# A bank of its own for the last weighted sum, a later exponential, and head 2 divided on VectorE, in a two-layer graph attention kernel

**Profile.** How to read it: one execution, slowest core, us unless ns; L and a number is a source line. 1 busy time by engine, 2 the same in 40 slices (tenths; PEclk the granted TensorE clock), 3 DMA queues, 4 the chain that set the end, 5 groups by cost and what they waited for, 6 DMA issues and landing times.

```text
span 239.0 us, 7320 instructions; the slowest of 8 cores (236.1 to 239.0 us)
## 1 busy us (share of the span) xinstructions
PE 205.2 (86%) x3010; PEld 178.7 (75%) x3010; DVE 199.1 (83%) x473; ACT 182.0 (76%) x283; POOL 47.3 (20%) x77
## 2 busy tenths in 40 slices
PE   8698999999879999979989999699999979899000
PEld 8355779898559999979857887577789979899000
DVE  2789898967989989999988799975799899897860
ACT  2679699767469999988898896456599999786260
POOL 2313565424600000000043344713000000000000
PEclk9979999999999999999999999979999999999755
DMA  5999204103980000202000000020200000000023
GB/s 135 264 313 342 98 3 125 51 4 110 326 266 7 3 3 3 90 3 90 4 1 3 0 3 0 0 90 1 90 3 0 7 0 3 3 4 5 0 94 90
DMA packets 7522, 15.76 MB, mean 66 GB/s; under 512 B 795, under 2 KB 3132, under 8 KB 7228
## 3 DMA queue, kind: packets, MB, share of 16 engines
q1 hardware_dynamic: 7068, 14.98, 20.1%
q10 hardware_dynamic: 416, 0.27, 0.4%
HBM read 13.15 MB, written 2.10 MB: 64 GB/s over the span
## 4 chain that ended last, share of the span: by engine, by line
DVE 31%; ACT 26%; PE 12%; issue 10%; DVEq 8%; ACTq 4%; DMA 3%; POOLq 2%; POOL 2%; SPq 0%
ACT alpha L829 11%; PE ps L1049 5%; DVE weights L1480 5%; DMA x_cols<-in_xT_halves 3%; DVE alpha L1267 2%; DVE gated_lo L1295 2%; DVE weights L1475 2%; DVE edge L1240 2%; ACT edge L650 2%; PE ps L1160 2%; PE ps L1076 1%; ACTq L705 1%; DVE prod_full L1485 1%; DVE weights L1344 1%; ACT ps L622 1%
## 5 line engine op out<-in xcount | busy, mean ns | idle before, releaser
L1160 PE MATMUL ps<-step_rhs,weights 128*128 128x130 f16 x1024 | 82.6, 219 | 4.1 <-DVE weights L1480 4.0
L1160 PEld LDWEIGHTS ps<-step_rhs,weights 128*128 128x128 f16 x1024 | 63.4, 97 | 5.3 <-DVE weights L1480 2.9
L1164 PE MATMUL ps<-edge_rhs,edge 128*128 128x65 f16 x768 | 67.3, 193 | 0.0
L829 ACT ACTIVATE alpha<-weights,dst_steep 128x1024 bf16<-128x1024 f32 x58 | 62.3, 1136 | 3.4 <-DVE weights L1480 2.8
L1164 PEld LDWEIGHTS ps<-edge_rhs,edge 128*128 128x128 f16 x768 | 58.8, 97 | 0.0
L1049 PE MATMUL ps<-x_parts,weights 128*128 128x256 f16 x384 | 46.2, 279 | 2.0 <-DVE weights L1344 1.1
L1049 PEld LDWEIGHTS ps<-x_parts,weights 128*128 128x128 f16 x384 | 37.6, 100 | 7.6 <-issue 1.4
L1480 DVE TENSOR_TENSOR weights<-alpha,edge 128x1024 f16<-128x1024 bf16 x58 | 38.3, 685 | 1.2 <-ACT alpha L829 0.9
L526 POOL TENSOR_TENSOR values<-alpha,values 128x896 f16<-128x896 f32 (+6 forms) x14 | 16.5, 1180 | 82.5 <-ACT alpha L638 70.1
L1006 PE MATMUL ps<-cols_hi,gated_hi 128*128 128x512 f16 (+3 forms) x44 | 11.0, 333 | 3.3 <-ACT gated_hi L666 2.0
L1267 DVE TENSOR_TENSOR alpha<-alpha,ps 128x896 f32<-128x896 f32 (+7 forms) x15 | 10.8, 718 | 3.0 <-ACT ps L622 3.0
(11 more groups left out here) (201 smaller groups left out, 381.0 us busy)
## 6 DMA issues: line engine op xcount, KB each, us to landing
adj_cols<-in_adjT SPq DMA_DIRECT2D x9, 512.0 KB, 7.7
adj_cols<-in_adjT_halves SPq DMA_DIRECT2D x6, 512.0 KB, 12.3
x_cols<-in_xT_halves SPq DMA_DIRECT2D x4, 512.0 KB, 5.4
x_rows<-in_x_tiles SPq DMA_DIRECT2D x2, 1024.0 KB, 10.6
out<-prod_leak SPq DMA_DIRECT2D x2, 512.0 KB, 3.3
out<-x_rows SPq DMA_DIRECT2D x3, 256.0 KB, 2.3
adj_cols<-in_adjT_halves SPq DMA_DIRECT2D x2, 256.0 KB, 10.6
W_ext<-in_W SPq DMA_DIRECT2D x1, 256.0 KB, 13.2
```

Source lines behind the costliest of these rows:

```text
L829: nc.scalar.activation(above[:, k % RING, :], src_all[:, h, :], ACT.Relu, bias=dst_steep[:, t, h:h + 1], scale=STEEP).then_inc(above_ready, 1)
L1160: last = nc.tensor.matmul(bank[:, at:at + 2 * F1], step[:, n % STEPS, own], step_rhs[:, part, j, h, :], start=(h >= 1 and i % 3 == 0 and j ...
L1164: last = nc.tensor.matmul(bank[:, at + F1:at + 2 * F1], edge[:, j, own], edge_rhs[:, part, j, h, :], start=False, stop=(j == RT - 1 and pa ...
```

**Old kernel.**

| | us |
|---|---|
| three timed runs, median (lowest to highest) | 240.06 (239.92 to 241.4) |
| the profiled execution's own time | 240.79 |
| its span on the slowest core, core 2 | 239.0 |
| spans of the eight cores | 236.1 to 239.0 |
| busy: TensorE / its weight loads / VectorE / ScalarE / GpSimd | 205.2 / 178.7 / 199.1 / 182.0 / 47.3 |

**Computes.**

```python
# layer 0, per batch: 1024 nodes, 256 features; adj holds only 0 and 1 here
e0    = leaky(einsum('bid,bjd->bij', x * a0, x))            # 0.2 for negative
alpha = sigmoid(where(adj == 1, e0, -max))
x     = layernorm(x + einsum('bij,bjd->bid', alpha, x) + bias)
# layer 1: H = 4 heads of F = 64
Wh    = (x @ W).reshape(B, N, H, F)
e     = leaky_relu(e_src[:, :, None] + e_dst[:, None], 0.2)  # per head, from Wh
alpha = softmax(where(A > 0, e, -1e9), axis=2)
x     = layernorm(x + elu(einsum('bijh,bjhf->bihf', alpha, Wh)).reshape(B, N, H * F))
```

**Patch.** In batch 1 the last weighted sum follows the one before it, ahead of the transposes of x1 rows 2 and 3; in both batches it has bank 3 of its own and waits for the last `leak` in place of a sum being taken. ScalarE does the old batch's exponential behind `squash` of t=4 in place of t=3, and VectorE's wait for it moves into `take_sum(0)`, behind the statistics of row 0. For head 2 of the last batch VectorE divides, ScalarE does one exponential of the whole head, and VectorE the relu and the addition; the sixteen activations of `grow_late` go. Of the last eight rows VectorE normalises 0, 4, 5, 6 in place of 0, 4, 5 and ScalarE waits for row 6 before its store; the copy of the flag moves ahead of the second `invert_roots`.

```diff
-BY_VECTOR = ((0,), (4, 5))
+BY_VECTOR = ((0,), (4, 5, 6))
+        def sum_bank(t):
+            return 3 if t == RT - 1 else 6 + t % 2
...
-                    if t == 3:
+                    if t == 4:
                         finish_last(0)
-                    elif t == 2:
+                    if t in (2, 3):
                         pass
...
-                def grow_late():
-                    act.wait_ge(late_inverted, 1)
-                    for t in range(RT):
-                        last = nc.scalar.activation(closing_out[:, t, H - 2, :], attended[:, t, H - 2, 0:F], ACT.Relu,
-                                                    scale=inv_sum[:, t, H - 2:H - 1])
-                    last.then_inc(late_relu, 1)
-                    for t in range(RT):
-                        last = nc.scalar.activation(closing_exp[:, t, H - 2, :], attended[:, t, H - 2, 0:F], ACT.Exp,
-                                                    scale=inv_sum[:, t, H - 2:H - 1])
-                    last.then_inc(closing_grown, 1)
...
                 if closing(b):
-                    grow_late()
+                    grow_closing(H - 2)
                     grow_closing(H - 1)
...
-                normalise_closing(1, range(3 * RT // 4, RT))
+                normalise_closing(1, (RT - 1,))
+                act.wait_ge(closing_low_ready, 4)
                 act.drain()
...
-                    if t >= 2:
+                    if t == RT - 1:
+                        pe.wait_ge(leaked, b * RT + RT - 1)
+                    elif t >= 2:
                         pe.wait_ge(sum_taken, b * RT + t - 1)
-                    total = ps[:, 6 + t % 2, 0:D]
+                    total = ps[:, sum_bank(t), 0:D]
...
-                    if s == 2 and later(b) or s >= 3:
+                    if s == 2 and later(b) or s >= 3 and not (s == RT + 1 and later(b)):
                         add_up(s - 2)
                     if s == RT:
+                        if later(b):
+                            add_up(RT - 1)
                         turn_x1(2)
                         turn_x1(3)
...
-                    add_last(t)
+                    if t:
+                        add_last(t)
                     if t + 1 < RT:
                         finish_last(("relu", t + 1))
                     dve.drain()
                     nc.vector.bn_stats(stats[:, t, :], x1_rows[:, t, :])
+                    if t == 0:
+                        finish_last(("begin", 0))
+                        add_last(0)
+                        dve.drain()
                     stats_last(t)
...
-                    if s == 3:
-                        finish_last(("begin", 0))
...
                 if closing(b):
+                    dve.drain()
+                    nc.vector.tensor_tensor(attended[:, :, H - 2, 0:F], attended[:, :, H - 2, 0:F],
+                                            inv_sum[:, :, H - 2:H - 1].to_broadcast([P, RT, F]), ALU.mult).then_inc(closing_divided, 1)
                     add_closing(1)
-                    finish_late()
+                    relu_closing(H - 2)
+                    dve.drain()
+                    add_closing(H - 2)
                     dve.drain()
                     for t in range(RT):
                         nc.vector.bn_stats(closing_stats[:, t, 0, :], x_rows[:, t, 0:(H - 1) * F])
...
                 normalise_rows(BY_VECTOR[0])
+                dve.wait_ge(beyond_summed, 1)
+                nc.vector.tensor_copy(flag_sb[:], ps[0:1, 0, 0:1])
                 invert_roots(1)
                 normalise_rows(BY_VECTOR[1])
```

More of the change, by code:

```diff
@@ L336, in fast_path @@
         closing_grown = sem("closing_grown")
-        late_inverted = sem("late_inverted")
-        late_relu = sem("late_relu")
         closing_root = sem("closing_root")
@@ L1352, in free_sum @@
                     dve.wait_ge(summed, b * RT + t + 1)
-                    nc.vector.scalar_tensor_tensor(x1_rows[:, t, :], ps[:, 6 + t % 2, 0:D], 0.5, x_rows[:, t, :],
+                    nc.vector.scalar_tensor_tensor(x1_rows[:, t, :], ps[:, sum_bank(t), 0:D], 0.5, x_rows[:, t, :],
                                                    ALU.mult, ALU.add).then_inc(sum_taken, 1)
@@ L1608, in invert @@
                 if closing(b) and h == H - 2:
-                    last.then_inc(late_inverted, 1)
+                    pass
                 elif h == H - 1 and not closing(b):
@@ L1664, in add_closing @@
                 nc.vector.scalar_tensor_tensor(own, closing_exp[:, :, h, :], 1.0, own, ALU.min, ALU.add)
[L1667 to L1673, removed]
             def finish_closing(h):
@@ L1723, in _ @@
             close()
-            dve.wait_ge(beyond_summed, 1)
-            nc.vector.tensor_copy(flag_sb[:], ps[0:1, 0, 0:1])
 def general_path(nc, x, xT, adj, gates, bias, W, a_src, a_dst, out, flag_sb, fast_stored):
```

**Effect.** New time over old: 0.9902, so faster.

| | before | after |
|---|---|---|
| timed runs, median (lowest to highest), us | 240.18 (239.92 to 241.4) | 238.06 (237.86 to 238.58) |
| ratio, 95% interval | | 0.9902 (0.988 to 0.9924) |
| the profiled execution's own time / its span on core 2, us | 240.79 / 239.0 | 238.02 / 235.8 |
| spans of the eight cores, us | 236.1 to 239.0 | 234.4 to 235.8 |

The times of the two kernels side by side, cut at marks that both traces have. Each entry is the difference of two start times in the timeline; "mask 4" is VectorE's masking of the transposed triangle of t=3, "mask 5" that of t=4.

The account below looks back on a forecast made before the run. VectorE was taken to bound layer 0's first place; all gains counted as on the path: 0.6 + 1.4 + 0.5 + 0.1 = 2.6 us, less some 0.1, gives 2.5 us and 237.6 us, range 236.3 to 239.3.

Parts of the forecast that it names:

- The likeliest outcome: Whole kernel: faster by over 1%, chance 0.52, against 0.44 for within 1% and 0.04 for slower.
- its new place: Layer 0, batch 1: last weighted sum ahead of the transposes ends about 155, removing VectorE's whole 1.36 us wait; counted 1.4 us.
- The failed step: the exponential: Layer 0, batch 1: exponential behind t=4's squash brings squash and leak about 0.8 us sooner; counted 0.6 us.
- 0.1 us for drains: Whole kernel: some 0.1 us taken by new order and drains, subtracted from the 2.6 us sum.
- The division of head 2: Ending: four VectorE passes of 0.69 us replace ScalarE's sixteen activations, ending near 219.8 instead of 220.3; 0.5 us.
- The last normalisation: End: ScalarE drops one of four normalisations, 0.5 us, but stores follow without a gap, so counted 0.1 us.
- The way to a slower kernel: TensorE's clock falls among the value products and stays low into attention, costing 5 us, for 242.5 us; slower's chance 0.04.

**Why the forecast held, and where its steps failed.**

The forecast of 237.6 us, in 236.3 to 239.3, holds the measured 238.06 us; a gain of 2.5 us was predicted and 2.1 came. The likeliest outcome, faster by over 1%, is left open by a ratio of 0.9902 (0.988 to 0.9924). The sum came out close partly by luck: a gain that nobody counted stood in for one that was given back.

**Main cause: the clock of TensorE behind a hole.** The largest part of the gain, 0.94 of 2.1 us, came from the last weighted sum, which no longer runs at TensorE's lower clock. The sum was to gain 1.4 us by its new place, because TensorE idled between the last two sums and came back at a lower clock. That is what happened, but only where the clock fell. Before, TensorE idled 2.2 us between the two sums on all eight cores; in the profiled execution the sum behind the hole took 4.1 to 4.45 us on five cores and 2.78 us on three. The five gained 1.35 to 1.47 us from the change, the three 0.0. With the sum put back in its old place and bank alone, three of eight cores showed about 4 us and the kernel took 239.0 us, 0.94 us more. With the old place and the hole filled by products of ones, all eight cores showed 2.78 us. Over all profiled executions with the hole, 12 of 24 cores fell to the lower clock; of those without it, 0 of 40. What the forecast missed is that the 1.36 us for which VectorE waited for this sum was all clock: at full clock the late sum ends just as VectorE is ready for it. The forecast took the price from the slowest core of one execution; by the medians of the timed runs the place is worth 0.94 us. The bank of its own gave nothing: with the new place but the old bank the sum took 2.78 us on all eight cores and the kernel 238.02 us. The Trainium skill (TensorE: Matmul & The Clock Gate, "What's actually happening") says that throttled is the default and that activity releases it; the filled hole agrees, with useless products as the activity.

**The failed step: the exponential.** Its move on ScalarE was to give 0.6 us, since VectorE waited 1.47 us for a squash that stood behind it. The wait did fall, to 0.65 us, and VectorE came 0.65 us sooner to its next masking of a transposed triangle. Then it was given back whole: VectorE's first normalisation of x1, ahead of schedule, started in the same moment as a GpSimd subtraction and took 1.07 us in place of 0.38 on all eight cores. The forecast followed the waits and not what the earlier VectorE would run into. That the collision was the cause is shown by moving the first two normalisations to where GpSimd idles: they took 0.41 us, the gain held to the last sum and the kernel took 237.1 us, 1.0 us less than the changed one. With the exponential put back, the stretch from the squash of t=3 to the masking behind the collision took 12.8 us, as in the changed kernel. The Trainium skill (SBUF — State Buffer, "Who interferes with whom") says that VectorE's `tensor_scalar` in a two-port mode and GpSimd share a pair of ports as an exclusive lock, and that whoever issues first holds it for the whole instruction; the trace agrees so far as GpSimd kept its 0.92 us and the normalisation, a `tensor_scalar`, ended at 140.89 us behind GpSimd's 140.74, but no row shows the mode of the instruction or which of the two came first.

**Not counted: two holes of VectorE.** Two idle times of 0.43 and 0.45 us for which the profile names no releaser, one in each batch, are gone, 0.35 us each, because the change put one more drain into VectorE's program. The kernel before with nothing but that drain lost both holes and took 239.74 us against 240.45, 0.7 us less by the medians (ratio 0.9977, 0.9959 to 0.9995); with the exponential and its drain put back they returned, and the time rose by 0.4 us. The forecast charged 0.1 us for drains; it did not look for idle time put down to issue. Each hole stood right behind a drain. Where the hole is gone, the drain itself starts some 0.36 us later, while VectorE still has work: by this reading the delay did not go, but one instruction more moved it to where it is hidden. No run tests that reading.

**The division of head 2** on VectorE was to give 0.5 us and gave 0.65 by the traces: from VectorE's last steps to the statistics 4.26 to 4.27 us on all cores of the six executions with it, 4.91 to 4.95 on those of the two without. It was not undone alone. The forecast had the four passes end 4.35 us behind the start of the last steps (219.8 against 215.45); they ended 4.19 us behind it.

**The last normalisation**: taking one of ScalarE's last four away was counted at 0.1 us. ScalarE's store was issued 0.49 us sooner, but took 3.8 us to land in place of 2.8 on core 2, and in these two executions the time from it to the end grew by 0.49 us in the mean of eight cores. Over all profiled executions that mean is 6.25 and 6.31 us with the old ending and 6.49 to 6.74 us with the new one, so on average 0.3 us was given back and some 0.2 stayed. It was not tested by itself. The forecast's reason, stores that follow each other without a gap, fits core 2: there the DMA engines are fully busy from 229 to 231 us of the changed kernel.

**The way to a slower kernel**, a clock that falls among the value products and stays low into the attention, did not come: the changed kernel shows a granted clock of 1.00 from 150 to 166 us on all eight cores, though TensorE was busy for only 2.51 and 2.71 of 4 us in two of those stretches on core 2:

```profile
154.00:158.00 4.00, 2.51 (x23) 2.08 (x22) 3.74 (x13) 3.29 (x10) 0.88 (x2) 1.00 0.01 2
158.00:162.00 4.00, 2.71 (x24) 1.99 (x22) 2.24 (x8) 2.33 (x9) 2.12 (x5) 1.00 0.39 131
```

Its products there stand in pieces, with no hole longer than 1.5 us. So no run shows the price put on this way; the forecast's own sum for it, 237.6 and 5 us, makes 242.6 and not 242.5.

In sum, by stage: 0.9 us of the time by the clock (the sum put back alone), 0.4 to 0.7 by the two holes (the exponential put back, the drain added alone), 0.65 by the division (traces), 0 by the exponential and some 0.2 by the last row (traces): 2.2 to 2.5 us, beside a measured 2.1. Stages need not add up to the last tenth where the slowest core, not always the same one, makes the time.

**What to carry to other kernels.**

Read a wait behind an engine's hole on several cores before pricing it. If some cores show it and others do not, look at the granted clock before blaming the order; here filling the hole with useless products brought the same 2.78 us as reordering. When an engine is made earlier, look for what it will meet there: an instruction that grew with no wait ahead of it, beside another engine's that started at the same moment, may be a collision, and moving it by a few instructions tests that. List the idle times that the profile puts down to issue before and after a change; 0.4 to 0.7 us came and went here with one drain.

**What was not expected of the hardware.**

Of equal holes of 2.2 us in TensorE half led to the lower clock and half did not (12 of 24 cores in three executions), and each execution had both; what decides it stays open. An added drain that waits for nothing made the kernel 0.7 us faster by the medians; what the delay of some 0.35 us behind the two holes is stays open. And of 0.49 us by which the last store was issued sooner, 0.3 us on average was gone again by the end: on core 2 it landed 3.8 us behind its issue in place of 2.8.
